# A fused attention, expert and quantized layer on eight cores: values ahead of the queries, one weight load cut in two, and weight turns moved in among the experts

## The diff under test

- First layer: the first two value groups of head 0 come in front of q, two more between q and the scores; only two are left after the scores. Three warm-up products (`WARM_CTX`) are taken out. ScalarE copies the first values ahead of the scores of head 0.
- w1 is loaded in two pieces with a semaphore each, rows 0 to 5 and rows 6 to 10; the last piece of the down weights goes between them.
- VectorE's last two row maxima of w1 and their inverses move one unit later (units 15 and 16).
- The first two of the five early groups of w1's turns go among the last experts' turns and down products, the first one's copy goes ahead of ScalarE's table load. The PSUM banks of the groups are put in another order; the wait for their copies ahead of the scores changes with it.
- The turn of the scales goes between the two halves of the layer-3 scores, into another bank, and its copy goes from VectorE to ScalarE.

```diff
--- before.py
+++ after.py
@@ -44,10 +44,8 @@
 WARM_START = 6
 WARM_CST = 2
 WARM_COPY = 2
-WARM_CTX = 3
 WARM_GN = 1
 WARM_LN = 2
-WARM_LN3 = 1
 WARM_SCORES = 5
 WARM_QUANT = 4
 WARM_HIDDEN = 16
@@ -222,7 +220,7 @@
         wo_in = sem("wo_in")
         raw_in = [sem(f"raw_in{i}") for i in range(RAWS)]
         down_in = [sem(f"down_in{i}") for i in range(CH // W2PART)]
-        w1_in = sem("w1_in")
+        w1_in = [sem(f"w1_in{i}") for i in range(2)]
         w2_in = sem("w2_in")
         sw_out = sem("sw_out")
         sw_in = sem("sw_in")
@@ -342,8 +340,8 @@
 
         ACC, GU, HT_PS = bank[0][:, 0:D], bank[1:4] + [bank[7], bank[6]], bank[4:6]
         rest, chosen, wsum = bank[5][:, D:D + E + GUARDS], bank[5][:, D + 32:D + 32 + E], bank[5][:, D + 64:D + 65]
-        LOGITS, SWT_PS = GU[0][:, UP:FIRST], bank[5][0:QROWS, 0:P]
-        WQ_PS = [bank[i] for i in (3, 7, 6, 4, 5, 3, 7, 5, 0)]
+        LOGITS, SWT_PS = GU[0][:, UP:FIRST], bank[4][0:QROWS, 0:P]
+        WQ_PS = [bank[i] for i in (7, 6, 3, 4, 5, 3, 7, 5, 0)]
 
         S_BANK = [bank[1], bank[2], bank[3], bank[7]]
         SCORES = [[S_BANK[b][:, q * S:(q + 1) * S] for q in range(ST)] for b in range(B)]
@@ -358,7 +356,8 @@
         PIECES = [(w1n, slice(r, min(r + 3, R1)), range(r, min(r + 3, R1))) for r in range(0, R1, 3)]
         PIECES += [(w2n, slice(c, c + 1), range(R1 + c, R1 + c + 1)) for c in range(KD)]
 
-        ROWS_AT = [12, 13, 14, 15]
+        W1_SPLIT = 6
+        ROWS_AT = [12, 13, 15, 16]
         SCALE_GROUPS = [range(0, 6), range(6, R1)]
         W1_PIECES = len(PIECES) - KD
 
@@ -415,8 +414,9 @@
             for k in range(15, UNITS):
                 up_weights(k)
             down_weights(3)
-            sp.dma_start(w1n[:], w1).then_inc(w1_in, 16)
+            sp.dma_start(w1n[:, 0:W1_SPLIT, :], w1[:, 0:W1_SPLIT, :]).then_inc(w1_in[0], 16)
             down_weights(4)
+            sp.dma_start(w1n[:, W1_SPLIT:, :], w1[:, W1_SPLIT:, :]).then_inc(w1_in[1], 16)
             sp.dma_start(w2n[:], w2).then_inc(w2_in, 16)
 
 
@@ -627,7 +627,9 @@
 
             def weight_rows(rows):
                 if 0 in rows:
-                    dve.wait_ge(w1_in, 16)
+                    dve.wait_ge(w1_in[0], 16)
+                if W1_SPLIT in rows:
+                    dve.wait_ge(w1_in[1], 16)
                 if R1 in rows:
                     dve.wait_ge(w2_in, 16)
                 a, b = rows[0], rows[-1] + 1
@@ -645,7 +647,7 @@
 
             extra = {s: [lambda i=i: weight_rows(PIECES[i][2])] for i, s in enumerate(ROWS_AT)}
             extra[UNITS - 1] = [lambda: weight_rows(PIECES[W1_PIECES][2])]
-            for rows, s in zip(SCALE_GROUPS, (13, 15)):
+            for rows, s in zip(SCALE_GROUPS, (13, 16)):
                 extra[s].append(lambda rows=rows: weight_inverses(rows))
             gate_top()
             gate_weights()
@@ -694,8 +696,6 @@
             maximum(2)
             inverse_sums(1)
             maximum(3)
-            dve.wait_ge(sw_turned, 1)
-            nc.vector.tensor_copy(sw_rows[:], SWT_PS).then_inc(sw_copied, 1)
 
             def scaled(b, q):
                 nc.vector.tensor_scalar(prob[:, b, q, :], prob[:, b, q, :], rsums[:, b, q:q + 1], None,
@@ -818,9 +818,6 @@
             nc.scalar.copy(whh, WHH_PS.rearrange("p (h e) -> p h e", h=H1)).then_inc(whh_copied, 1)
             act.wait_ge(q_done, 1)
             nc.scalar.copy(qs, Q_PS.rearrange("p (h q) -> p h q", h=H1)).then_inc(q_copied, 1)
-            act.wait_ge(scores_done, 1)
-            act.wait_ge(rstd_ready, 1)
-            nc.scalar.activation(sco[:, 0, :], SC_PS[0], ACT.Copy, scale=rstd[:, 0:1]).then_inc(scores_copied, 1)
 
             def values_copy(h, pair):
                 act.wait_ge(v_done, 4 * h + 2 * pair + 2)
@@ -828,6 +825,9 @@
                                V_PS[h][pair][:]).then_inc(v_copied[h], 1)
 
             values_copy(0, 0)
+            act.wait_ge(scores_done, 1)
+            act.wait_ge(rstd_ready, 1)
+            nc.scalar.activation(sco[:, 0, :], SC_PS[0], ACT.Copy, scale=rstd[:, 0:1]).then_inc(scores_copied, 1)
             values_copy(0, 1)
             values_copy(1, 0)
             high_weights(0)
@@ -865,11 +865,14 @@
                 scale_rows(SCALE_AT.get(e, ()))
             act.wait_ge(inverses_ready, 2)
             nc.scalar.activation(sw[:, 0:R1], sw_top[:, 0:R1], ACT.Copy, scale=1.0 / QMAX).then_inc(sw_ready[0], 1)
+            turned_weights(0)
             nc.scalar.activation(table[:], table[:], ACT.Exp)
-            for i in range(EARLY_TURNS):
+            for i in range(1, EARLY_TURNS):
                 turned_weights(i)
             act.wait_ge(xn3_ready, 1)
             nc.scalar.copy(xres[:], ACC).then_inc(x3_copied, 1)
+            act.wait_ge(sw_turned, 1)
+            nc.scalar.copy(sw_rows[:], SWT_PS).then_inc(sw_copied, 1)
 
             def exponential(b):
                 for q in range(ST):
@@ -936,23 +939,24 @@
                 last = mm(WHH_PS[:, h * HD:(h + 1) * HD], wht_s[:, h, :], wht_s[:, h, :], start=True, stop=True)
             last.then_inc(whh_done, 1)
             warm(WARM_COPY, 3)
+
+            def values1(h, b, dst, o):
+
+                for s in range(ST):
+                    t = b * S + s * P
+                    last = mm(dst[:, o + s * HD:o + (s + 1) * HD], ctxt[:, h, t:t + P], wh_s[:, h, :], start=True, stop=True)
+                last.then_inc(v_done, 1)
+
+            pe.wait_ge(ctxt_in[0], 16)
+            values1(0, 0, V_PS[0][0], 0)
+            values1(0, 1, V_PS[0][0], ST * HD)
             pe.wait_ge(whh_copied, 1)
             pe.wait_ge(xt_copied, 1)
             for h in range(H1):
                 last = mm(Q_PS[:, h * P:(h + 1) * P], whh[:, h, :], xt[:, h, :], start=True, stop=True)
             last.then_inc(q_done, 1)
-            warm(WARM_CTX, 3)
-
-            def values1(h, b, dst, o):
-
-                for s in range(ST):
-                    t = b * S + s * P
-                    last = mm(dst[:, o + s * HD:o + (s + 1) * HD], ctxt[:, h, t:t + P], wh_s[:, h, :], start=True, stop=True)
-                last.then_inc(v_done, 1)
-
-            pe.wait_ge(ctxt_in[0], 16)
-            values1(0, 0, V_PS[0][0], 0)
-            values1(0, 1, V_PS[0][0], ST * HD)
+            values1(0, 2, V_PS[0][1], 0)
+            values1(0, 3, V_PS[0][1], ST * HD)
 
             pe.wait_ge(q_copied, 1)
             for h in range(H1):
@@ -961,9 +965,8 @@
                     last = mm(SC_PS[h][b * R:(b + 1) * R, :], qs[:, h, b * R:(b + 1) * R],
                               ctxt[:, h, b * S:(b + 1) * S], start=True, stop=True)
                 last.then_inc(scores_done, 1)
-            for h, pair in ((0, 1), (1, 0)):
-                values1(h, 2 * pair, V_PS[h][pair], 0)
-                values1(h, 2 * pair + 1, V_PS[h][pair], ST * HD)
+            values1(1, 0, V_PS[1][0], 0)
+            values1(1, 1, V_PS[1][0], ST * HD)
 
             pe.wait_ge(scores_copied, 2)
             pe.wait_ge(cst_in, 16)
@@ -999,7 +1002,7 @@
             for c in range(KD):
                 pe.wait_ge(wy_ready, c + 1)
                 nc.tensor.transpose(WYT_PS[c], wy[:, c * P:(c + 1) * P], ident).then_inc(wyt_done, 1)
-            warm(WARM_TURN, 3)
+            warm(1, 3)
             pe.wait_ge(wo_scaled, 2 * KD)
             for c in range(KD):
                 pe.wait_ge(wyt_copied[c], 1)
@@ -1088,20 +1091,25 @@
                     down(s - 3)
             turn_hidden(UNITS - 3)
             down(UNITS - 4)
+            turn_weights(0)
             turn_hidden(UNITS - 2)
             down(UNITS - 3)
             turn_hidden(UNITS - 1)
             down(UNITS - 2)
+            turn_weights(1)
             down(UNITS - 1)
 
 
-            for i in range(EARLY_TURNS):
+            for i in range(2, EARLY_TURNS):
                 turn_weights(i)
-            warm(WARM_LN3, 1)
             pe.wait_ge(xn3_ready, 1)
             pe.wait_ge(keys_scaled, 1)
             for q in range(ST):
-                pe.wait_ge(wq_copied, 2 * q + 2)
+                pe.wait_ge(wq_copied, 3 + q)
+                if q:
+                    pe.wait_ge(sw_ready[0], 1)
+                    pe.wait_ge(isw_low_ready, 1)
+                    nc.tensor.transpose(SWT_PS, sw[:], ident).then_inc(sw_turned, 1)
                 for b in range(B):
                     rows = slice(b * R, (b + 1) * R)
                     last = mm(SCORES[b][q], xn[rows, q * P:(q + 1) * P], keys[rows, :], start=True, stop=True)
@@ -1122,15 +1130,12 @@
 
 
             pe.wait_ge(wq_copied, EARLY_TURNS)
-            pe.wait_ge(sw_ready[0], 1)
-            pe.wait_ge(isw_low_ready, 1)
-            nc.tensor.transpose(SWT_PS, sw[:], ident).then_inc(sw_turned, 1)
             pe.wait_ge(x3_copied, 1)
             warm(WARM_SCORES, 0)
+            pe.wait_ge(sw_copied, 1)
             for b in range(B - 1):
                 if b == 1:
                     mm(PV_PS, ident, xres[:], start=True, stop=False)
```

(8 more changed lines are left out.)

## What the kernel has to compute

```python
x = x + L0_xattn(layernorm(x), ctx, ctx)     # Q,K,V = heads of x/ctx times Wh; scores * decay, summed over the batch,
                                             # A = max(|sum|, 1); O = A V; groupnorm; relu(x Wg) * Y @ Wo
x = x + L0_ffn(layernorm(x))                 # top 6 of 16 experts (silu(g) * u @ w2) and 2 shared units
x = x + L1_xattn(layernorm(x), ctx, ctx)     # softmax attention along the other axis, softmax(q k) v, times gamma
x = x + L1_ffn(layernorm(x))                 # 8-bit quantize-dequantize of x, w1 (1408 x 256), h, w2 (256 x 704)
# _quant_dequant(v): scale = max(max|v| per row / 127, 1e-8); clip(round(v / scale)) * scale
```

## Baseline

| | |
|---|---|
| time, median of 2 runs | 81.9 us (81.78 to 82.02) |
| the profiled execution: its time / span of its slowest core | 81.48 us / 79.8 us |
| span of the cores | 78.3 to 79.8 us |
| busy: TensorE, VectorE, ScalarE, GpSimd | 70.9, 42.9, 45.1, 47.3 us |
| granted TensorE clock of the slowest core | 1.000 |
| DMA | 14.95 MB, mean 187 GB/s |

### Its profile

How to read it: one execution, slowest core, us unless ns; L and a number is a source line. 1 busy time by engine, 2 the same in 40 slices (tenths; PEclk the granted TensorE clock), 3 DMA queues, 4 the chain that set the end, 5 groups by cost and what they waited for, 6 DMA issues and landing times.

```text
span 79.8 us, 1405 instructions; the slowest of 8 cores (78.3 to 79.8 us)
## 1 busy us (share of the span) xinstructions
PE 70.9 (89%) x462; PEld 53.9 (68%) x465; DVE 42.9 (54%) x128; ACT 45.1 (57%) x102; POOL 47.3 (59%) x66
## 2 busy tenths in 40 slices
PE   3989999999899999999999949989996969899830
PEld 1266779964698899999999929856952638354520
DVE  1420062365617846333344079997848947589650
ACT  6111167634699998655572203992889999622300
POOL 5130229969999999999999930074575604323020
PEclk9999999999999999999999999999999999999999
DMA  0778999999999999999999940000000038000001
GB/s 8 140 271 259 344 272 337 312 290 288 347 307 348 322 359 317 308 339 315 342 320 325 312 175 25 0 0 8 0 0 0 3 53 350 23 0 0 0 8 66
DMA packets 4929, 14.95 MB, mean 187 GB/s; under 512 B 557, under 2 KB 1082, under 8 KB 4794
## 3 DMA queue, kind: packets, MB, share of 16 engines
q1 hardware_dynamic: 4922, 14.86, 57.5%
HBM read 14.72 MB, written 0.14 MB: 186 GB/s over the span
## 4 chain that ended last, share of the span: by engine, by line
PE 29%; DMA 26%; DVE 20%; POOL 12%; issue 4%; ACT 3%; SPq 1%; DVEq 0%
DMA w1n<-w_dram 23%; POOL up_lo L458 10%; PE bank L1060 5%; PE bank L950 5%; PE bank L916 4%; PE bank L1047 3%; DMA xres<-x_dram 3%; DVE arena L738 3%; DVE sw_max L637 3%; DVE hid L617 2%; DVE nmx L678 2%; PE bank L1107 1%; DVE hid_t L625 1%; POOL rstd L451 1%; DVE arena L701 1%
## 5 line engine op out<-in xcount | busy, mean ns | idle before, releaser
L458 POOL TENSOR_TENSOR up_lo<-up_raw,up_hi 128x704 fp32r<-128x704 f32 (+1 forms) x18 | 30.0, 1700 | 0.7 <-ACT up_hi L777 0.7
L916 PE MATMUL bank<-zeros_b 128*128 128x512 bf16 x44 | 13.2, 425 | 1.3 <-DVE zeros_b L542 1.2
L777 ACT CAST up_hi<-up_raw 128x704 fp32r<-128x704 f32 (+1 forms) x18 | 13.9, 785 | 0.2 <-DMA up_raw<-moe_up_dram 0.2
L1047 PE MATMUL bank<-down_w,hid_t 128*128 128x256 f32 x50 | 13.7, 384 | 0.1
L1025 PE MATMUL bank<-up_hi,xt_hi 128*128 128x352 f32 (+1 forms) x36 | 11.0, 387 | 0.2 <-ACT xt_hi L845 0.2
L860 ACT ACTIVATE sg<-bank,rstd 128x176 f32<-128x176 f32 x18 | 7.3, 411 | 6.7 <-PE bank L1025 6.7
L625 DVE COPY hid_t<-bank 128x128 f32<-128x128 f32 (+1 forms) x18 | 6.1, 339 | 8.3 <-PE bank L1037 8.1
L1047 PEld LDWEIGHTS bank<-down_w,hid_t 128*128 128x128 f32 x50 | 8.3, 190 | 1.3 <-DVE hid_t L625 0.7
L1025 PE MATMUL bank<-up_hi,xt_lo 128*128 128x352 f32 (+1 forms) x36 | 8.8, 324 | 0.0
L1025 PE MATMUL bank<-up_lo,xt_hi 128*128 128x352 f32 (+1 forms) x36 | 8.7, 324 | 0.0
L916 PEld LDWEIGHTS bank<-zeros_b 128*128 128x128 bf16 x47 | 4.9, 106 | 5.1 <-DVE zeros_b L542 1.2
(11 more groups left out here) (177 smaller groups left out, 113.2 us busy)
## 6 DMA issues: line engine op xcount, KB each, us to landing
up_raw<-moe_up_dram SPq DMA_DIRECT2D x17, 352.0 KB, 12.6
down_w<-moe_down_dram SPq DMA_DIRECT2D x5, 640.0 KB, 14.5
w1n<-w_dram SPq DMA_DIRECT2D x1, 1408.0 KB, 18.5
arena<-ctx_t_dram SPq DMA_DIRECT2D x2, 512.0 KB, 7.0
sw_b<-sw_dram SPq DMA_DIRECT2D x1, 832.0 KB, 4.9
w2n<-w_dram SPq DMA_DIRECT2D x1, 704.0 KB, 20.3
up_raw<-moe_first_dram SPq DMA_DIRECT2D x1, 368.0 KB, 8.2
arena<-wo_dram SPq DMA_DIRECT2D x1, 256.0 KB, 7.4
```

The source lines that it names most:

```text
L458: nc.gpsimd.tensor_tensor(up_lo[:, k % WBUFS, 0:w], up_raw[:, k % RAWS, 0:w], up_hi[:, k % WBUFS, 0:w].bitcast(F32), ALU.subtract).then_in ...
L777: nc.scalar.copy(up_hi[:, k % WBUFS, 0:w], up_raw[:, k % RAWS, 0:w]).then_inc(w_hi, 1)
L916: mm(bank[b][:], zeros_b[:, 0:P], zeros_b[:], start=True, stop=True)
L1047: last = mm(ACC, hid_t[:, e % HTS, o:o + P], down_w[:, j, :], start=False, stop=j == CH - 1)
```

## Expected

Bound: one chain through the first layer's TensorE products, GpSimd's stream and a nearly always busy TensorE in the experts, then LN3 and the scores. +0.6 -1.1 +0.4 -0.2 -0.2 = -0.5 us, so 81.4 us, range 80.4 to 82.4 us.

## Timing with the edit

Change in run time: -0.56%.

Over 32 executions the changed kernel takes 81.72 us (median), the kernel before 82.07 us over 31. The ratio is 0.9944 with a 95% interval of 0.9916 to 0.9971, so the change gives 0.46 us (0.24 to 0.69 us) of 82.07 us. It is faster, but by less than 2%.

The account below looks back on a forecast made before the run.

Parts of the forecast that it names:

- largest term: Experts: rows 0 to 5 of w1 land about 2 us earlier, which removes TensorE's stop: -1.1 us.
- the turn of the scales: Layer-3 scores: VectorE's copy of 0.18 us leaves the chain: -0.2 us.
- the turns of w1: Eight of 20 transposes go among the experts, where TensorE has about 0.5 us of gaps: +0.4 us there, -0.2 us after.
- the first layer: Start of the experts: q and the scores stand behind values waiting for the context, delaying VectorE's sum over wo: +0.6 us.
- The strongest way to the other side: w1's first piece lands hardly earlier, VectorE still holds TensorE up, other costs stay: about 82.4 us; no chance of its own.

## Looking back

### Why the prediction was right in its sum, and in which steps it was not

The prediction was 81.4 us for a kernel that had taken 81.9 us, a gain of 0.5 us. Measured were 81.72 us against 82.07 us, a ratio of 0.9944 (0.9916 to 0.9971), a gain of 0.46 us. The sum came out through luck: its largest term was right, and the errors of the others cancel. Against the prediction the turn of the scales came out 0.64 us worse and the later row maxima 0.54 us worse, the turns of w1 0.44 us better and the first layer between 0.16 and 0.75 us better (by its worst case and by the median of the cores).

**The main cause is the split of w1's load.** Put alone into the kernel before, it gave 1.05 us (0.67 to 1.42 us; ratio 0.9872, interval 0.9826 to 0.9918). On another chip three variants of the changed kernel that kept the split had ratios of 0.977 to 0.989 to the kernel before, and the one with w1 in a single load again had 1.0102 (1.0014 to 1.0189). Before, VectorE stood 1.1 to 2.8 us in its program order at the row maxima of unit 12, waiting for all of w1, with the next hidden products behind it, and TensorE ran out of them: from the first to the last of the experts' up products it took 28.16 us on the best core and 29.52 us on the one that the profile calls slowest. After, it takes 28.14 to 28.30 us on all eight. The prediction counted -1.1 us here, from the 1.12 us that TensorE had waited on the slowest core, and the split alone gave just that. It also said that the first piece would land about 2 us earlier; from issue to landing the median of the cores fell from 17.8 to 15.6 us.

**The rest of the change gives over half of it back**, about 0.6 us by the difference of the two measured gains (1.05 and 0.46 us; their intervals are wide, and they come from separate comparisons). The stretches, which hardly differ from core to core, say where:

- *The scales turned between the halves of the layer-3 scores, and their copy moved from VectorE to ScalarE: predicted -0.2 us, measured +0.44 us.* This step failed. The prediction counted VectorE's copy of 0.18 us that leaves the chain, and priced the turn on TensorE at nothing. But the scores are products on 32 rows of the array and the turn is one on all 128, and the trace shows 0.33 us without any wait between the last weight load of the one and the first of the other. The scores take 1.56 us from first to last instead of 1.15 us, and VectorE's copy, once off the chain, gave nothing back that shows. VectorE and ScalarE go from the first half straight on to the second, so the whole delay arrives at the end: with the turn put back behind the scores, and VectorE's copy back too, the stretch from the layer-3 to the layer-4 statistics fell from 10.49 us to 10.05 us. The gap of 0.33 us was already in the profile before, ahead of the same turn, where nothing on the chain stood behind it (at 59.14 us on core 0, in the row below this list; the profile names ScalarE's copies of w1 there, but these had ended at 58.77 us and the scores' last load at 58.80 us). The full-height warm-up products behind the second half of the scores start with the same 0.33 us, so it goes with the step from 32 rows to 128. The Trainium skill, "TensorEngine Tiling (Array Packing)", section Key Properties, says that changing the tiling mode, and not just the tile, drains TensorE; the 0.33 us in this trace agree with it.
- *Eight of w1's turns among the experts: predicted +0.4 us there and -0.2 us behind, measured 0 and -0.24 us.* The second half was right in size: with 12 and not 20 turns ahead of the scores, and without the warm-up product between them, the scores start 0.46 us after the scaling of the keys starts instead of 0.70 us. The prediction did not name the warm-up product, and no run tells its share. The first half was wrong. With the turns behind the experts again, the stretch from the last up product to the layer-3 statistics stayed at 5.78 us. TensorE waits there for VectorE (0.56 us for one hidden product alone), and the turns fit into that. With the row maxima early they may cost 0.09 us (5.24 us against 5.15 us in the kernel before with the split alone).
- *VectorE's last two row maxima of w1 moved one unit later: not priced at all, measured +0.54 us.* The last of them now stand ahead of the last unit's hidden product on VectorE, and the layer-3 statistics wait for that. With the maxima back at their old units, and all else as changed, the stretch from the last up product to those statistics fell from 5.78 us to 5.24 us on three of the four cores that can be read and to 5.44 us on the one that waited 0.64 us for the second piece of w1, while the up products took 0.05 us more. The prediction's +0.4 us for the turns was thus near the true size of a cost whose cause it had not named.
- *First layer, values ahead of q: predicted +0.6 us, measured +0.44 us on some cores and a gain on others.* q's own time behind the context, about 0.5 us, was read rightly: on three cores of the kernel before the way from the landed context to the input of layer 2 takes 11.15 or 11.16 us, where the new order takes 11.59 us. But the prediction read the order of events from one core, whose context had landed late (8.4 us) and found TensorE done with q. On four others, whose context landed at 7.2 to 7.6 us, the old order took 11.9 to 12.1 us: there the context has landed while TensorE still has q and the three warm-up products behind it to do. On core 3 the context landed at 7.58 us, these products ended at 8.83 us, and the first values started 1.08 us behind the landing. The new order has neither in front of the values, and the prediction gave no price to that. The median of the eight cores falls by 0.15 us. In the changed kernel with q ahead again the same way took 12.10 us in the median, and in the kernel before with the split alone 12.56 us, so the gain there may be larger. The later start of VectorE's sum over the weight wo, for which the prediction had counted half a microsecond of waiting on GpSimd, is real (3.95 us and not 2.62 us behind the context), but adds nothing to q's 0.44 us. The kernel with q ahead again had a ratio of 0.9885 (0.9807 to 0.9963), which can't tell 0.3 us, so what this part is worth in the kernel's time is open.

The row of the turn in the kernel before (core 0):

```profile
59.14 0.09 PEld L1127 LDWEIGHTS bank<-ident,sw 128*13 128x13 f32 x1 [0.33 <-ACT w1q L783]
```

Summed by the stretches against the kernel before with the split alone: from the last up product to the layer-3 statistics 5.78 - 5.15 = +0.63 us, from there to the layer-4 statistics 10.49 - 10.31 = +0.18 us, and -0.15 us in the median of the first layer make +0.66 us, against the 0.6 us that the measured gains leave.

**The strongest way to the other side** in the prediction was a first piece of w1 that lands hardly earlier because one DMA engine lags (its terms, +0.6, +0.4, -0.4 and -0.2 us, come to 82.3 us, where it wrote about 82.4 us). In the main comparison it did not come: the first piece took 15.2 to 16.1 us from issue to landing where the whole had taken 16.7 to 18.5 us. On the chip where the kernel before took 84.37 us it came in part. In the variant with the turn of the scales put back the first piece took 16.2 to 18.5 us, VectorE waited up to 3.1 us for it, and the up products took up to 29.94 us; the single load there took 17.6 to 19.6 us, with up to 4.2 us of waiting. Whether a lagging engine was the reason, no run shows.

### What to carry to other kernels

An engine that waits for a load in the middle of its program order delays all that stands behind the wait, so load first the piece that is asked for first, and place the work that needs the rest as late as the load demands and no later: here one unit too late put 0.5 us onto the end. Before a product that only keeps TensorE busy goes ahead of work that waits for a load, look at the core where the load lands first: there it is in the way. A small product on all 128 rows between two groups on 32 rows cost more than its own time here (0.41 us for one turn, with a gap of 0.33 us ahead of it), so it goes where nobody waits for the second group. When eight cores run the same program, find the stretches that are equal on all of them (here to 0.02 us), and read small costs there rather than in the kernel's time; what differs between cores hangs on loads, and there one core is not the kernel.

### What the runs showed that I had not expected

- A load can land after most of what was queued behind it has moved. When w1 landed at 46.3 us in the kernel before, 1344 KB of loads stood behind it in the queue; but the page's DMA row shows 175 GB/s in the slice up to 47.9 us and 25 GB/s in the next. By an estimate from that row only some 0.3 MB were left to move at 46.3 us, so about 1 MB of the later loads had already moved. The Trainium skill, "DMA: Bandwidth & Descriptors", section "Two DMAs through the same engine are not ordered", says that nothing orders transfers across the 16 engines, and this row agrees.

```profile
GB/s 8 140 271 259 344 272 337 312 290 288 347 307 348 322 359 317 308 339 315 342 320 325 312 175 25 0 0 8 0 0 0 3 53 350 23 0 0 0 8 66
```

- The same kernel differs by chip more than this change is worth: the kernel before took 84.37 us on one chip and 81.85 us on another. w1 as one load made VectorE wait 1.1 to 2.8 us in the kernel before in the main comparison, and 2.1 to 4.2 us in the changed kernel with one load on the slower chip.
